# Experts' raw weights loaded in four pieces of 256 KB instead of one transfer of 1 MB

**Profiler page.** One profiled execution on the slowest core, in us unless ns is written; L12 is line 12 of the kernel. 1 busy time (PEld: TensorE's weight loads), 2 busy tenths in 40 slices (PEclk: granted clock), 3 DMA queues, 4 the chain that ended last, 5 costly groups with the idle time before them and its releaser, 6 DMA issues. The chain is left out here.

```text
span 1531.1 us, 26865 instructions
## 1 busy us (share of the span) xinstructions
PE 1301.7 (85%) x7520; PEld 915.9 (60%) x7521; DVE 961.5 (63%) x1870; ACT 714.1 (47%) x1280; POOL 532.5 (35%) x460
## 2 busy tenths in 40 slices
PE   4997999999999999679998446998988889998960
PEld 4785444444444444257776345877777778887850
DVE  5874677777777777266554597655555555655632
ACT  3332377777777777522222011444444444555520
POOL 2332212122122122021212102665666666666740
PEclk9998599999999999879999678999999999999995
DMA  6778778879899887353331113788788888888878
GB/s 193 203 206 216 193 207 209 226 203 220 225 210 220 226 208 188 116 176 111 114 120 49 48 55 114 169 193 195 174 185 187 191 192 182 186 207 186 173 106 329
DMA packets 177163, 272.09 MB, mean 178 GB/s; under 512 B 38048, under 2 KB 105632, under 8 KB 168896
## 3 DMA queue, kind: packets, MB, share of 16 engines
q1 hardware_dynamic: 142112, 184.70, 43.3%
q0 software_dynamic: 32672, 82.33, 25.9%
q10 hardware_dynamic: 2304, 4.20, 0.7%
HBM read 160.79 MB, written 109.84 MB: 177 GB/s over the span
## 5 line engine op out<-in xcount | busy, mean ns | idle before, releaser
L673 DVE TENSOR_REDUCE a_tops<-a_top_ps 128x1 f32<-128x512 f32 x512 | 329.5, 685 | 128.0 <-PE a_top_ps L734 128.0
L627 ACT ACTIVATE a_probs<-a_logit_ps 128x1024 f32<-128x1024 f32 x256 | 257.5, 1024 | 70.3 <-PE a_logit_ps L744 69.0
L1541 POOL DMA_INDIRECT sums_scr<-e_y,row_sum x128 | 202.4, 1581 | 166.3 <-DMA sums_scr<-e_y,row_sum 90.4
L734 PE MATMUL a_top_ps<-k_op,q_op 48*128 48x512 f32 x512 | 187.2, 520 | 3.5 <-DVE a_tops L673 3.4
L1599 DVE TENSOR_SCALAR e_y<-e_y_ps,xg 128x512 f32<-128x512 f32 x128 | 96.1, 751 | 107.1 <-issue 48.5
L597 POOL TENSOR_TENSOR a_less_hi<-a_minus,a_one 4x512 fp32r<-4x512 f32 x32 | 33.0, 1030 | 357.7 <-ACT a_minus L633 357.7
L1623 PE MATMUL e_h_ps<-w_hi,e_xT_lo 128*128 x512 | 151.3, 295 | 4.0 <-DVE e_xT_lo L1586 3.0
L1562 ACT ACTIVATE e_relu<-e_h_ps 128x256 f32<-128x256 f32 x128 | 49.1, 383 | 222.7 <-PE e_h_ps L1625 222.7
L734 PEld LDWEIGHTS a_top_ps<-k_op,q_op 48*128 48x128 f32 x512 | 79.3, 191 | 117.6 <-DVE a_tops L673 78.1
L1624 PE MATMUL e_h_ps<-w_hi,e_xT_hi 128*128 x512 | 148.2, 289 | 0.0
L1625 PE MATMUL e_h_ps<-w_lo,e_xT_hi 128*128 x512 | 148.0, 289 | 0.0
(11 more groups left out here) (304 smaller groups left out, 2562.9 us busy)
## 6 DMA issues: line engine op xcount, KB each, us to landing
wt_scr<-a_w_turned SPq DMA_DIRECT2D x32, 1024.0 KB, 4.3
w_raw<-wt_scr SPq DMA_DIRECT2D x32, 1024.0 KB, 8.8
w_raw<-in_L_ffn_W SPq DMA_DIRECT2D x32, 512.0 KB, 4.9
a_w_raw<-in_L_ffn_W SPq DMA_DIRECT2D x32, 512.0 KB, 5.0
q_op<-qT_scr SPq DMA_DIRECT2D x192, 64.0 KB, 4.4
k_op<-kT_scr SPq DMA_DIRECT2D x192, 64.0 KB, 4.6
sums_scr<-m_zeros POOLq DMA_DIRECT2D x18, 256.0 KB, 2.3
p_x<-in_x SPq DMA_DIRECT2D x4, 1024.0 KB, 11.6
```

Source lines behind the costliest of these rows:

```text
L627: act.activation(probs[s % 2][:, 2 * slot:2 * slot + 2, :].rearrange("p j q -> p (j q)"), logit_ps[slot][:], ACT.Exp, scale=1.0 / math.sqr ...
L673: dve.reduce_max(tops[i][:, head, c:c + 1], top_ps[odd][:], AX.X).then_inc(top_found, 1)
L734: pe.matmul(top_ps[odd][:], q_op[i][rows, pair, c * P:(c + 1) * P], k_op[i][rows, pair, :], start=True, stop=True).then_inc(top_scored, 1)
L1541: pool.indirect_dma_start(out=sums_scr[b % 2], out_offset=bass.IndirectOffsetOnAxis(ap=row_sum[:, b:b + 1], axis=0), in_=y[b % DEEP][:], i ...
```

**Timings so far.**

- median of 3 runs: 1528.41 us (1527.76 to 1529.01)
- the profiled execution's own time: 1532.72 us
- its span: 1531.1 us
- its mean granted TensorE clock: 0.928
- experts' stage in it: about 940 to 1475 us
- TensorE matmuls busy in the whole span: 1301.7 us (85%)
- GpSimd busy in the whole span: 532.5 us (35%)
- DMA, whole span: 272.09 MB, mean 178 GB/s

**Computes.**

```python
D, M, E, K = 512, 256, 32, 6          # W1: (E, M, D), W2: (E, D, M)
idx, w = _route(xf, Wr, br)           # 6 experts per token, with weights
gate = jnp.zeros((T, E), w.dtype).at[jnp.arange(T)[:, None], idx].add(w)
def step(acc, ew):
    w1, w2, g = ew
    h = jnp.square(jax.nn.relu(xf @ w1.T)) @ w2.T
    return (acc + g[:, None] * h, None)
```

**Change tried.** A load of an expert's raw weights becomes four DMAs of 128 rows of 2 KB (512 columns), each with a semaphore of its own, and each is issued as soon as VectorE has split the same chunk of the expert that was in the buffer before. ScalarE waits for each chunk before it splits it, instead of for the whole expert before the first chunk.

```diff
-def load_turned(sp, u, wt_scr, w_raw, w_in, expert_at):
+def load_turned(sp, u, wt_scr, w_raw, w_in, w_low, expert_at):
 
     e = sp.value_load(expert_at[0:1, u:u + 1], min_val=0, max_val=EXPERTS - 1)
-    sp.dma_start(w_raw[u % W_RAW][:], wt_scr[bass.ds(e, 1)].rearrange("o p n -> (o p) n")).then_inc(w_in[u % W_RAW], 16)
+    for c in range(W_CHUNK):
+        if u >= W_RAW:
+            sp.wait_ge(w_low, W_CHUNK * (u - W_RAW) + c + 1)
+        cols = chunk_of(0, c)[2]
+        sp.dma_start(w_raw[u % W_RAW][:, cols], wt_scr[bass.ds(e, 1), :, cols].rearrange("o p n -> (o p) n")).then_inc(w_in[u % W_RAW][c], 16)
...
-    if c == 0:
-        act.wait_ge(w_in[u % W_RAW], 16 * (u // W_RAW + 1))
-        if u >= W_SLOTS:
-            act.wait_ge(y_done, WINDOW * (u - 3))
+    act.wait_ge(w_in[u % W_RAW][c], 16 * (u // W_RAW + 1))
+    if c == 0 and u >= W_SLOTS:
+        act.wait_ge(y_done, WINDOW * (u - 3))
...
                 for u in range(W_RAW, EXPERTS):
-                    sp.wait_ge(w_low, W_CHUNK * (u - W_RAW + 1))
-                    load_turned(sp, u, wt_scr, w_raw, w_in, expert_at)
+                    load_turned(sp, u, wt_scr, w_raw, w_in, w_low, expert_at)
...
-        w_in, x_in = [sem(f"w_in{j}") for j in range(W_RAW)], [sem(f"x_in{i}") for i in range(len(xg))]
+        w_in, x_in = [[sem(f"w_in{j}{c}") for c in range(W_CHUNK)] for j in range(W_RAW)], [sem(f"x_in{i}") for i in range(len(xg))]
```

**After the run.** New time over old: 0.9576, so faster.

The changed kernel takes 1464.66 us (median of 4 runs, 1462.28 to 1467.63); the kernel before, run beside it, 1528.71 us (1527.76 to 1533.35). The ratio is 0.9576, 95% interval 0.9543 to 0.9608: 64 us faster.

What follows compares the result with a forecast made beforehand. The prediction took DMA (about 3.6 us a block) and TensorE (3.45), waiting on each other, to bound the experts' stage at 3.85. (4.19 - 3.85) x about 120 blocks = 40 us less gave 1489 us, range 1466 to 1515.

Steps and rivals of the forecast that it cites:

- The step that failed: Experts' stage: a block takes 3.85 us after the change, where it took 4.19 us before.
- The cause: Experts' stage: once per window the 1 MB load runs beside gathers and adds; TensorE stands 43.2 us in 26 waits.
- The path: Experts' stage: GpSimd waits 88.1 us for adds to land, its next gather is late, TensorE stands 43.2 us for rows.
- that surcharge: Experts' stage: 0.40 us a block, from TensorE's 3.45 to 3.85, for two nearly full resources waiting on each other.
- The 3.45: TensorE's own pace, 3.45 us a block of 24 matmuls, from 174 matmuls in 25 us at the experts' stage's end.
- the same sum: Experts' stage: (4.19 - 3.85) x about 120 blocks = 40 us less.
- The cross-check that misled: Experts' stage: the 40 us gain lies near the 43.2 us of TensorE's direct waits for gathered rows.
- the low clock: Experts' stage: TensorE's clock at 0.50 after waits for gathered rows; the change removes most of it.
- Small packets: Experts' stage: 2 KB packets, some 8 KB before, may raise the weights' 18.4% of DMA time by a few points.
- the way to a slower kernel: Experts' stage: small packets cost double, 101% is asked of DMA, about 1540 us; slower by over 0.2% had chance 0.07.
- DMA as a bound: Experts' stage: after the change the DMA engines bound a block's pace at about 3.6 us.
- Outside the stage: Rest of the kernel: nothing changes; VectorE, critical in the routing, does not wait for the first loads.

**Why the prediction was wrong.**

The burst of the loads was named rightly as the cause and its worth was put too small: 1489 us was forecast with a range from 1466, and 1464.66 us came. The step that failed is the pace of a block after the change; a part of the path from the burst to TensorE was wrong too.

- **The cause.** It said that once per four blocks the load of 1 MB delays gathers and adds, and that this leaves TensorE waiting. That is so, and it is the main cause of the 64 us: from 960 to 1380 us TensorE was idle for 46 us before the change and for 5 us after it. With the four pieces kept but issued together, the kernel took 1515.05 us (0.9878 of before), and TensorE waited 27.2 us in 23 waits for gathered rows; with pieces of 256 KB spread over the blocks, 1464.66 us (0.9576) and 0.8 us of such waits. With the pieces spread but rows of 8 KB, as in the transfer of before, the ratio was 0.9518: when the bytes are asked for decides, not the size of the packets.
- **The path.** It said that GpSimd waits for an add to land, that its next gather is then late, and that TensorE stands for it. In the trace of the kernel before, from 960 to 1450 us, TensorE stood for none of the 29 gathers issued behind such a stop of over 1 us. All its 26 waits were for gathers that left without one and took 7.5 to 9.5 us to land (median 8.6; after the change the median of all gathers is 5.8). The burst reached TensorE mainly by the slow landing of the gathers, not by GpSimd's 88.1 us of waits.
- **The step that failed: the pace left after the change.** It took 3.85 us a block, because two nearly full resources that wait on each other, TensorE at 3.45 us and the DMA engines at 3.6, would not reach their own paces. Measured are 3.587 us (455.5 us from the first to the last add, 127 intervals). With the loads left out altogether it was 3.550 us: that is TensorE's own pace, and the spread loads add 0.04 us to it, not the 0.40 us that the prediction set between 3.45 and 3.85. No row stood behind that surcharge, and this term alone makes the miss: with 3.587 the same sum gives (4.19 - 3.587) x 120 = 72 us, against 70 us between the two traces. The 3.45 came from 25 us at the end of the stage and was 0.1 us too low as a floor, an error toward a larger gain that the other outweighed.
- **The cross-check that misled.** The sum of 40 us was backed by its lying near the 43.2 us of TensorE's direct waits for gathered rows. That nearness was chance. A stall costs more than its wait. From 960 to 1380 us TensorE was idle for 46 us before and 5 after, and its 2369 matmuls of before were busy for 374 us where the changed kernel's average makes 353: 21 us of slowness beside a granted clock of 0.96, which is 1.00 after the change. The prediction named the low clock, but a comparison with direct waits alone leaves it out. How much of the 21 us is the clock alone was not isolated.
- **Small packets.** It expected the weights' share of DMA time to grow by a few points, and it did, from 18.4% to 22.1%. But most of that is the shorter time for the same bytes: per MB the packets took 0.184 x 16 x 490 / 29.36 = 49.1 us before and 0.221 x 16 x 425 / 28.58 = 52.6 us after, 7% more, and 53.6 us in the kernel with spread rows of 8 KB (23.7% of 420 us, 29.70 MB). So the 7% is not the price of small rows, and the way to a slower kernel, packets of double price, is refuted. Also the kernel with rows of 8 KB was not slower than that with 2 KB (0.9518 against 0.9576, intervals that overlap), so small rows brought no gain of their own.
- **DMA as a bound.** It took 3.6 us a block as a bound by the DMA engines from the sum of shares. That the changed kernel went at 3.587 us, at a DMA share of 0.97, is a coincidence and does not bear this out: without the loads the share fell to 0.84 and the pace only to 3.550 us, and the kernel with rows of 8 KB did as much work in 420 us at a share of 1.00 (2811 matmuls against 2788). The share is not a fixed demand that can be added up (below). What set the pace was TensorE.
- **Outside the stage** nothing moved, as forecast: the first add starts at 959.2 us before and 958.5 after, and the span's difference is that of the stage.

**What to carry to other kernels.**

A large transfer that nobody waits for can still set the pace, by what it delays: look in windows of a few us at whether the waits of the busiest engine come once per such transfer, and compare the landing times of the small, urgent transfers with the lead they are issued with. If so, cut the large one into pieces at the rate of the work; here half the size, 512 KB, already brought 3.8% of the 4.2%. And when pricing it, count the whole stretch around a stall, not only its wait, and try TensorE's own pace as the outcome where DMA can be made even, as here (3.587 us a block against 3.550): a DMA share near 1 is no proof that DMA bounds.

The Trainium skill, "DMA: Bandwidth & Descriptors", section "Rules for kernel authors", advises 1 MiB or more per DMA for the highest bandwidth. For one transfer's own rate the traces agree: 1 MB landed in 9.1 us (median), 256 KB in 5.2 us, so four times the bytes took less than twice the time. For the kernel it is the other way: the transfers of 1 MB gave 1528.71 us with 189 GB/s from 960 to 1380 us, and those of 256 KB 1464.66 us with 217 GB/s, because this stage needed its urgent small transfers early.

**What the runs showed of the hardware that was not expected.**

- **The DMA share is elastic.** The packets of gathers and adds took 83.4% of 16 engines over 420 us for 63.27 MB with the loads left out: 0.834 x 16 x 420 / 63.27 = 88.6 us per MB. With the loads beside them it was 75.0% over 425 us for 63.21 MB, 80.7 us per MB. The same work shows less time in company than alone, so loads of 22% more share came on top of an 84% without reaching 106%. So the free part of a stretch can't be read off as 100% less the share. Why a packet takes longer when no loads run beside it was not looked into.
- **The harm of a burst does not grow evenly with its size.** 1 MB at once 0.988 (rows of 2 KB), 512 KB 0.962 (rows of 4 KB), 256 KB 0.958 (rows of 2 KB): doubling from 256 to 512 KB cost 0.4%, within the intervals, from 512 KB to 1 MB 2.6%.
- **Rows of 2 KB helped only inside a burst**, 1.2% (interval 0.8 to 1.7). Two rows fit: TensorE waited 27.2 us for gathered rows in 420 us with them and 39.2 us with rows of 8 KB. That gathers and adds get turns more often between small packets would explain it; this is only argued, no run isolates it from the four semaphores that the same kernel has.
